# Linear attention's front: the order of the first head's convolutions and key matrices, and where the second head's keys are projected

## The chip, the cores and the metric

The kernel runs on the 8 cores of one Trainium2 chip. Each core has its own part of the batch (2 of 16 sequences) and works without the others; there is no collective. The metric is the device time of the slowest core, in microseconds (us). The engines are named as in the profile: PE (TensorE; PEld its weight loads), DVE (VectorE), ACT (ScalarE), POOL (GpSimd) and SP (SyncE, which here only issues DMAs).

## What is computed

Two transformer layers, each with a post-normalization after its attention and after its feed-forward part. The input is 16 sequences of 256 tokens with 256 features. The change touches only the third of the four stages:

```
x = layernorm(x + L0_attn(x))      # softmax attention, 16 heads
x = layernorm(x + L0_ffn(x))       # ternary gated feed-forward
x = layernorm(x + L1_attn(x))      # gated delta rule: the linear attention of this text
x = layernorm(x + L1_ffn(x))       # 4-bit gated feed-forward
```

The linear attention has 16 key heads of 128 features, each with 2 value heads of 128, all in float32:

```
qkv = einsum('bsh,ch->bcs', x, W_qkv)
qkv = silu(causal depthwise convolution over 4 tokens of qkv)
q, k, v per head;  q = l2norm(q) / sqrt(128);  k = l2norm(k)
g = -exp(A_log) * softplus(a + dt_bias);  beta = sigmoid(b)
def step(state, (q_t, k_t, v_t, g_t, beta_t)):
    state = state * exp(g_t)
    delta = (v_t - state @ k_t) * beta_t
    state = state + outer(k_t, delta)
    return state, state @ q_t
y = norm_w * rmsnorm(y) * silu(z);  out = y @ W_out
```

## The kernel before, in words

**Heads and steps.** `linear_attention` loops over the 16 key heads. Per core a head is worked on for 2 sequences x 2 value heads, as four blocks of 128 columns; each sequence of 256 tokens is two chunks of 128. Instead of a scan over tokens the kernel inverts, for each block and chunk, the triangular matrix "identity plus decayed key products". The inverse is built in seven levels (`LEVELS`), each with a product to the left (`level_left`), a mask on DVE (`mask`) and two products to the right (`level_right`). The order on every engine is written out by hand: `front()`, then `step(n)` for n = 0 to 15, then `drain()`. In `step(n)`, `now` is head n, whose inverse is built; `ahead` is head n+1, which is projected, convolved and turned into matrices in the same step; `solving` and `output` are heads n-1 and n-2; `later` is head n+2. In step 0 there is no head that is solving or output, so step 0 holds less work.

**What a head goes through.** `project` (L1698) multiplies the head's weights by the activations: six products (two halves by three of high and low parts) of 512 columns into one bank of PSUM for each of K, Q, V0 and V1. The banks are 4, 5, 6 and 7 (`PB`). ACT copies a bank with the last tap (`scale_out`), DVE adds the three other taps (`conv`, lags 1 to 3, L1437), ACT applies silu. POOL squares keys and queries (`square`), PE sums the squares (`sums`), ACT adds a small constant (`norm_of`), POOL raises to the power -1/2 (`rnorm`), PE spreads the keys' lengths over bank 4 (`rk_cast`), and DVE multiplies them into the keys (`unit_k`, L1454). `scan` (L1449, L1450) makes the decays, four pairs per head. `keys` (PE, L1748 and L1749) multiplies keys by keys (part 0) and keys by queries (part 1), for each of two sequences b; `matrices` (DVE, L1464) multiplies them with the decays into `delta_matrices`. For head 0 the four results lie in different banks: b = 0 in banks 4 and 5, b = 1 in banks 0 (`YB`) and 3 (`WB`). `m16` (POOL, L1180) takes part 0 of both sequences, puts ones on the diagonal and rounds to 16 bits; with that the inverse can begin: `level_left(0, 0)` waits for it. `first_t` (DVE, L1563) makes the first right-hand factor from it. `turn_v` (PE, L1733) transposes the values into banks 6 and 7, and `keep_v` (ACT, L1290, L1291) copies them out; only after that may the next head's V0 and V1 be projected into these banks.

**Weights.** `kqv_high(m)` (ACT, L1246) rounds the weights of head m to their high part, `kqv_low(m)` (POOL, L1108) subtracts it. Both need the DMA of the head's weights (`kqv_loaded`) and, for the high part, that all four projections of the head before are done. `identities` (L1048) fills part of the masks' tile `y16` with unit matrices.

**Order at the front of head 0, before.** DVE: convolutions of K and Q, scans 0 and 1, `unit_k`, scans 2 and 3, convolution of V0, the four matrices (b = 0 part 0, b = 0 part 1, b = 1 part 0, b = 1 part 1), convolution of V1. Since `m16(0)` needs part 0 of both b, it waits for three of the four (`mp_done` at 3). POOL: squares, `rnorm(0,0)`, two more unit-matrix levels, `rnorm(0,1)`, `m16(0)`, `kqv_low(1)`. PE: projections, then sums, `rk_cast` and `keys` with idle products between them. `idle` (L30) is a product whose result nobody reads; it is there only to keep PE busy. After `keys(0, 1)` come four and three idle products in front of step 0. Step 0 on PE then is: `level_left(0,0)`, five idle products, K of head 1, `level_left(0,1)`, Q of head 1, `level_right(0,1)`, `turn_v` twice, V0 and V1 of head 1, `level_left(0,2)` and so on.

## Time and profile before

| what | us |
|---|---|
| median of 3 runs | 760.11 |
| the three runs | 759.13, 760.11, 826.74 |
| the profiled execution | 759.64 |
| its span (core 6, the slowest; 751.1 to 757.9 over the cores) | 757.9 |
| PE busy | 693.6 |
| DVE busy | 584.1 |
| ACT busy | 437.9 |
| POOL busy | 377.5 |

The profile is of one execution. "Busy" is the sum of an engine's instructions; a row of the timeline gives the start of an instruction (or of several alike in a row), how long it or the group took, the engine, the line of the kernel, what it writes and reads, and in brackets how long the engine had been idle before it and whose result ended that idle time. On one engine the next instruction's start lies often up to 0.1 us ahead of the end of the one before, since the instructions overlap at their edges. The linear attention begins at about 115 us; its front and step 0 lie between 115 and 171 us.

### The profile page before, as it was taken

Reading aid. Unit: us, or ns where it says so; the run is one execution under the profiler, and the core shown is the slowest. Engines: PE = TensorE matmul, PEld = TensorE weight load, DVE = VectorE, ACT = ScalarE, POOL = GpSimd, SP = SyncE. Lnnn points to the kernel's source line nnn. Section 1 sums busy time; section 2 is a strip of 40 time slices with the busy share of each in tenths; the row PEclk is TensorE's granted clock in tenths of the full one; section 3 lists DMA queues with packets and bytes.
Section 4 is the critical chain, followed back from the end, with each engine's and each line's share of the span. In section 5 each row is a group of like instructions: output and inputs, shape, how many; then the busy total and the mean of one; then the engine's idle time right before and its main releaser. Section 6 shows DMA issues by size and latency. Waiting matters only on the chain. (4 is left out here: it accounts for less than half of the span.)

```text
span 757.9 us, 16226 instructions; the slowest of 8 cores (751.1 to 757.9 us)
## 1 busy us (share of the span) xinstructions
PE 693.6 (92%) x6272; PEld 597.2 (79%) x6272; DVE 584.1 (77%) x1098; ACT 437.9 (58%) x989; POOL 377.5 (50%) x373
## 2 busy tenths in 40 slices
PE   5997898779899999999999999999999988879996
PEld 4765687668788888888888888888888877768885
DVE  2694356788898898989989899898988974466554
ACT  2352544447777676766767767667766656424542
POOL 2353535325456564574745647465564552327440
PEclk9999999979999999999999999999999999989998
DMA  8700002120303303032030311303122005800000
GB/s 249 243 5 2 1 0 60 43 57 15 86 11 75 70 17 85 2 85 60 27 85 2 85 34 52 85 1 85 19 69 46 22 20 81 115 0 1 2 1 28
DMA packets 22987, 38.36 MB, mean 51 GB/s; under 512 B 4800, under 2 KB 11008, under 8 KB 22144
## 3 DMA queue, kind: packets, MB, share of 16 engines
q1 hardware_dynamic: 22912, 37.34, 20.0%
q8 instruction: 50, 0.82, 0.5%
q14 instruction: 25, 0.20, 0.1%
HBM read 36.74 MB, written 0.59 MB: 49 GB/s over the span
## 5 line engine op out<-in xcount | busy, mean ns | idle before, releaser
L1437 DVE SCALAR_TENSOR_TENSOR conv_out<-delta_banks,taps_head,conv_out 128x510 f32<-128x510 f32 (+2 forms) x192 | 139.4, 739 | 4.4 <-ACT conv_out L1241 2.5
L1554 DVE TENSOR_TENSOR y<-delta_banks,c_level 128x512 f16<-128x512 f32 x112 | 77.4, 691 | 26.4 <-PE delta_banks L1821 24.4
L1139 POOL TENSOR_TENSOR y_cols_low<-XT,y_cols_high 128x1024 fp32r<-128x1024 f32 x14 | 33.2, 2368 | 81.9 <-ACT y_cols_high L1265 81.9
L1464 DVE TENSOR_TENSOR delta_matrices<-delta_banks,decay 128x768 f32<-128x768 f32 x64 | 58.2, 953 | 17.7 <-PE delta_banks L1749 16.4
L1337 ACT ACTIVATE x<-delta_banks 128x512 f16<-128x512 f32 x80 | 47.7, 596 | 21.1 <-PE delta_banks L1839 21.0
L1241 ACT ACTIVATE conv_out<-delta_banks,taps_head 128x512 f32<-128x512 f32 x64 | 43.9, 686 | 24.6 <-PE delta_banks L1707 24.6
L1707 PE MATMUL delta_banks<-XT_high,w_kqv_high 128*128 128x512 f32 x128 | 55.0, 430 | 1.0 <-ACT v_rows L1291 0.7
L1838 PEld LDWEIGHTS delta_banks<-y,t 128*128 128x128 f16 x640 | 42.1, 98 | 16.0 <-issue 8.3
L1449 DVE TENSOR_TENSOR_SCAN decay<-decays_spread,decay_seeds 128x256 f32<-128x256 f32 x60 | 54.7, 911 | 0.0
L1342 ACT ACTIVATE t<-delta_banks 128x512 f16<-128x512 f32 x80 | 48.2, 602 | 11.1 <-PE delta_banks L1839 11.1
L1838 PE MATMUL delta_banks<-y,t 128*128 128x64 f16 x640 | 49.3, 194 | 4.4 <-DVE y L1554 4.0
L1707 PE MATMUL delta_banks<-XT_high,w_kqv_low 128*128 128x512 f32 x128 | 50.7, 396 | 0.0
L1278 ACT ACTIVATE conv_out<-conv_out 128x512 f32<-128x512 f32 x64 | 41.2, 644 | 16.4 <-DVE conv_out L1437 16.2
L1707 PE MATMUL delta_banks<-XT_low,w_kqv_high 128*128 128x512 f32 x128 | 50.7, 396 | 0.0
L1839 PE MATMUL delta_banks<-t,y 128*128 128x64 f16 x640 | 48.8, 193 | 0.0
L1180 POOL TENSOR_SCALAR_AFFINE_SELECT m<-delta_matrices 128x512 f16<-128x512 f32 x32 | 19.6, 636 | 58.6 <-DVE delta_matrices L1464 58.6
L1123 POOL TENSOR_TENSOR qk_squares<-conv_out 128x512 f32<-128x512 f32 x32 | 33.3, 1040 | 27.6 <-ACT conv_out L1278 27.6
L1870 PE MATMUL delta_banks<-w_solved,delta_matrices 128*128 128x128 f32 x256 | 36.5, 285 | 10.6 <-DVE w_solved L1576 10.6
L1131 POOL TENSOR_TENSOR qk_rnorm<-qk_norm,c_mhalf 128x4 f32<-128x4 f32 x32 | 33.6, 1050 | 21.5 <-ACT qk_norm L1282 21.5
L1870 PEld LDWEIGHTS delta_banks<-w_solved,delta_matrices 128*128 128x128 f32 x256 | 31.1, 191 | 14.1 <-DVE w_solved L1576 14.0
L1839 PEld LDWEIGHTS delta_banks<-t,y 128*128 128x128 f16 x640 | 41.2, 98 | 0.2
L1766 PE MATMUL delta_banks<-w_out_high,y_cols_high 128*128 128x256 f32 x128 | 38.0, 297 | 3.4 <-issue 2.2
(256 smaller groups left out, 2256.6 us busy)
## 6 DMA issues: line engine op xcount, KB each, us to landing
w_kqv_head<-in_w_in SPq DMA_DIRECT2D x16, 512.0 KB, 7.4
decays_spread<-decay_scratch SPq DMA_DIRECT2D x15, 512.0 KB, 6.5
w_z_head<-in_w_in SPq DMA_DIRECT2D x16, 256.0 KB, 3.2
w_out_head<-in_w_out SPq DMA_DIRECT2D x16, 256.0 KB, 6.8
up_words<-in_pg SPq DMA_DIRECT2D x1, 1024.0 KB, 9.9
up_words<-in_pu SPq DMA_DIRECT2D x1, 1024.0 KB, 12.9
up_words<-in_pd SPq DMA_DIRECT2D x1, 1024.0 KB, 15.8
delta_matrices<-in_sg SPq DMA_DIRECT2D x8, 128.0 KB, 5.8
```

Of the source, the lines that this page charges most:

```text
L1241: a.activation(cv[:, ct, :], bank[:, PB[ct], :], ACT.Copy, scale=cw[:, m % 2, ct, 3:4]).then_inc(s["conv_scaled"], 1)
L1278: a.activation(cv[:, ct, :], cv[:, ct, :], ACT.Silu).then_inc(s["silu_done"], 1)
L1337: a.activation(halves(flat(X16), lv, 0), packed(bank[:, XB[0], :], lv), ACT.Copy).then_inc(s["x_kept"], 1)
L1342: a.activation(halves(flat(T16), lv, 1), packed(bank[:, XB[1], :], lv), ACT.Copy).then_inc(s["t_kept"], 1)
L1437: v.scalar_tensor_tensor(acc[:, :, lag:256], raw[:, :, 0:256 - lag], cw[:, m % 2, ct, 3 - lag:4 - lag], acc[:, :, lag:256], ALU.mult, ALU. ...
L1449: v.tensor_tensor_scan(D[:, k, 0:256], by[:, k, :], seed[:, k, 0:256], 0.0, ALU.mult, ALU.add)
L1464: v.tensor_tensor(MP2[:, m % 3, 2 * b:2 * b + 2, part, :], bank[:, keys_bank(m, b, part), 0:384].unsqueeze(1).to_broadcast([P, 2, 384]), D ...
L1554: v.tensor_tensor(Y16[:, lv, :, :].rearrange("p g (b two s) -> p g b two s", two=2, s=1 << lv)[:, :, :, 0, :], bank[:, YB, :].rearrange("p ...
L1707: ins = t.matmul(bank[:, PB[ct], :], a[:, kk, ct * P:ct * P + P], b[:, kk, :], start=kk == 0 and k == 0, stop=kk == 1 and k == 2)
L1838: t.matmul(packed(bank[:, XB[0], o:o + 64], lv), T16[:, g, blocks[k]], halves(Y, lv, 0), start=True, stop=True)
L1839: last = t.matmul(packed(bank[:, XB[1], o:o + 64], lv), Y, halves(T16[:, g, blocks[k]], lv, 1), start=True, stop=True)
L1870: last = t.matmul(bank[:, to, blocks[k]], lhs(k), rhs[:, blocks[k]], start=True, stop=True)
```

## The change

Nothing is computed that wasn't before, and nothing is left out but idle products. The order changes on four engines, for head 0 alone and for the first projections of head 1:

- DVE: all four scans stand together, the convolution of V0 ahead of `unit_k`, that of V1 behind it, and then the four matrices, now part 0 of b = 0 and b = 1 first, then part 1 of both.
- POOL: all four unit-matrix levels are filled in one copy at the start; `kqv_low(1)` stands between the two `rnorm`; `m16(0)` waits for two matrices instead of three.
- ACT: `kqv_high(1)` stands ahead of both `norm_of`; in step 0 the two `keep_v` stand ahead of `scale_out(1, Q)`.
- PE: `project(1, K)` closes the front, in place of seven idle products; in step 0 both `turn_v` and two idle products follow `level_left(0,0)`, in place of five idle products and K of head 1; `turn_v` no longer stands behind `level_right(0,1)`. `project(1, K)` now waits for one matrix of head 0 (bank 4 free), `project(1, Q)` for three (bank 5 free), instead of all four. The waits of other heads are as before.

```diff
             def m16(m):
-                pool.wait_ge(s["mp_done"], m * 4 + 3)
+                pool.wait_ge(s["mp_done"], m * 4 + 3 if m else 2)
...
# POOL, front
-                identities(g, 3, 5)
+                identities(g, 3, LEVELS).then_inc(s["filled"], 1)
                 seeds(0)
                 square(0, 0)
                 square(0, 1)
                 rnorm(0, 0)
-                identities(g, 5, LEVELS).then_inc(s["filled"], 1)
+                kqv_low(1)
                 rnorm(0, 1)
                 m16(0)
-                kqv_low(1)
...
# ACT, front
                 decays.scalar_rows(act)
+                kqv_high(1)
                 norm_of(0, 0)
                 scale_out(0, V1)
                 norm_of(0, 1)
-                kqv_high(1)
...
# ACT, step
-                ahead(scale_out, Q)
                 if n == 0:
                     now(keep_v, 0)
                     now(keep_v, 1)
+                ahead(scale_out, Q)
...
# DVE, front
-                scan(0, 0)
-                scan(0, 1)
-                unit_k(0)
-                scan(0, 2)
-                scan(0, 3)
+                for k in range(4):
+                    scan(0, k)
                 for lag in (1, 2, 3):
                     conv(0, V0, lag)
-                matrices(0, 0)
-                matrices(0, 1)
+                unit_k(0)
                 for lag in (1, 2, 3):
                     conv(0, V1, lag)
+                for part in range(2):
+                    for b in range(2):
+                        matrices(0, b, (part,))
...
# PE, project
-                    pe.wait_ge(s["mp_done"], m * 4)
+                    pe.wait_ge(s["mp_done"], m * 4 if m > 1 else 1 + 2 * ct)
...
# PE, front
                 for b in range(2):
                     keys(0, b)
-                pe.wait_ge(s["scanned"], 4)
-                idle(XB[0], 4)
-                pe.wait_ge(s["mp_done"], 3)
-                idle(XB[0], 3)
+                project(1, K)
...
# PE, step
                 now(level_left, 0)
-                if n == 0:
-                    idle(XB[0], 5)
-                ahead(project, K)
+                if n:
+                    ahead(project, K)
+                else:
+                    now(turn_v, 0)
+                    now(turn_v, 1)
+                    idle(XB[0], 2)
                 now(level_left, 1)
                 solving(first, 0)
                 ahead(project, Q)
                 now(level_right, 1)
                 solving(residual, 0)
-                if n == 0:
-                    now(turn_v, 0)
-                    now(turn_v, 1)
                 ahead(project, V0)
```

On PE, at the end of the front and the start of step 0, this stands before: the last two products of `keys(0, 1)`, the seven idle products (L30), `level_left(0,0)` (L1821), five idle products and the first three of the six products that project K of head 1 (L1707).

```order
L1748 MATMUL delta_banks<-conv_out,k_unit 128x256
L1749 MATMUL delta_banks<-conv_out,k_unit 128x128
L30 MATMUL delta_banks<-XT_high 128x512 x7
L1821 MATMUL delta_banks<-ident,m 128x64 x8
L30 MATMUL delta_banks<-XT_high 128x512 x5
L1707 MATMUL delta_banks<-XT_high,w_kqv_high 128x512
L1707 MATMUL delta_banks<-XT_low,w_kqv_high 128x512
L1707 MATMUL delta_banks<-XT_high,w_kqv_low 128x512
```

On PE at the same place, after the change (L1746 and L1747 are `keys`, L1705 `project`, L1819 `level_left`, L1731 `turn_v`):

```order
L1747 MATMUL delta_banks<-conv_out,k_unit 128x128
L1705 MATMUL delta_banks<-XT_high,w_kqv_high 128x512
L1705 MATMUL delta_banks<-XT_low,w_kqv_high 128x512
L1705 MATMUL delta_banks<-XT_high,w_kqv_low 128x512
L1705 MATMUL delta_banks<-XT_high,w_kqv_high 128x512
L1705 MATMUL delta_banks<-XT_low,w_kqv_high 128x512
L1705 MATMUL delta_banks<-XT_high,w_kqv_low 128x512
L1819 MATMUL delta_banks<-ident,m 128x64 x8
L1731 MATMUL delta_banks<-c_ident,conv_out 128x128 x8
L30 MATMUL delta_banks<-XT_high 128x512 x2
L1819 MATMUL delta_banks<-y,m 128x64 x8
```

The six products of K moved from behind `level_left(0,0)` to the place of the seven idle products, and the transposes of the values moved up between the first two levels.

On DVE, at the end of the front before: the last scan (L1450; `unit_k` stands four rows further up), the convolution of V0 (L1437), the four matrices (L1464), the convolution of V1, and the first mask of step 0 (L1554).

```order
L1450 SCALAR_TENSOR_TENSOR decay<-delta_banks,decay_seeds 128x128
L1437 SCALAR_TENSOR_TENSOR conv_out<-delta_banks,taps_head,conv_out 128x2x255
L1437 SCALAR_TENSOR_TENSOR conv_out<-delta_banks,taps_head,conv_out 128x2x254
L1437 SCALAR_TENSOR_TENSOR conv_out<-delta_banks,taps_head,conv_out 128x2x253
L1464 TENSOR_TENSOR delta_matrices<-delta_banks,decay 128x2x384 x4
L1437 SCALAR_TENSOR_TENSOR conv_out<-delta_banks,taps_head,conv_out 128x2x255
L1437 SCALAR_TENSOR_TENSOR conv_out<-delta_banks,taps_head,conv_out 128x2x254
L1437 SCALAR_TENSOR_TENSOR conv_out<-delta_banks,taps_head,conv_out 128x2x253
L1554 TENSOR_TENSOR y<-delta_banks,c_level 128x512
```

On DVE from `unit_k` (L1453) to the first mask (L1553), after the change:

```order
L1453 TENSOR_TENSOR k_unit<-delta_banks,conv_out 128x512
L1436 SCALAR_TENSOR_TENSOR conv_out<-delta_banks,taps_head,conv_out 128x2x255
L1436 SCALAR_TENSOR_TENSOR conv_out<-delta_banks,taps_head,conv_out 128x2x254
L1436 SCALAR_TENSOR_TENSOR conv_out<-delta_banks,taps_head,conv_out 128x2x253
L1463 TENSOR_TENSOR delta_matrices<-delta_banks,decay 128x2x384 x4
L1553 TENSOR_TENSOR y<-delta_banks,c_level 128x512
```

Two pairs of scans and one convolution (three instructions) moved from behind `unit_k` to in front of it, and the convolution of V1 from behind the matrices to ahead of them.

## Rows read from the trace of the kernel before

**Rows 1.** The page's first part: busy us, share of the span, instructions.
```profile
PE 693.6 (92%) x6272; PEld 597.2 (79%) x6272; DVE 584.1 (77%) x1098; ACT 437.9 (58%) x989; POOL 377.5 (50%) x373
```
**Rows 2.** Timeline of DVE on core 6: `first_t` of heads 2 and 15.
```profile
201.97 0.68 DVE L1563 TENSOR_TENSOR t<-m,pair_columns 128x1024 f16<-128x1024 f16 x1
...
619.08 0.68 DVE L1563 TENSOR_TENSOR t<-m,pair_columns 128x1024 f16<-128x1024 f16 x1
```
**Rows 3.** Timeline of DVE on core 7: `first_t` of heads 0 and 15.
```profile
136.21 0.68 DVE L1563 TENSOR_TENSOR t<-m,pair_columns 128x1024 f16<-128x1024 f16 x1
...
614.15 0.68 DVE L1563 TENSOR_TENSOR t<-m,pair_columns 128x1024 f16<-128x1024 f16 x1
```
**Rows 4.** Timeline of PE on core 6, 133 to 151 us.
```profile
133.54 0.38 PE L1749 MATMUL delta_banks<-conv_out,k_unit 128*128 128x128 f32 x2
...
137.65 0.96 PE L30 MATMUL delta_banks<-XT_high 128*128 128x512 f32 x3 [2.79 <-DVE delta_matrices L1464]
139.02 0.61 PE L1821 MATMUL delta_banks<-ident,m 128*128 128x64 f16 x8 [0.41 <-POOL m L1180]
...
143.71 0.48 PE L1707 MATMUL delta_banks<-XT_high,w_kqv_high 128*128 128x512 f32 x1
...
145.20 0.20 PE L1838 MATMUL delta_banks<-y,t 128*128 128x64 f16 x1
...
145.69 1.07 PE L1733 MATMUL delta_banks<-c_ident,conv_out 128*128 128x128 f32 x8
147.50 0.50 PE L1707 MATMUL delta_banks<-XT_high,w_kqv_high 128*128 128x512 f32 x1 [0.74 <-ACT v_rows L1291]
...
150.41 0.41 PE L1821 MATMUL delta_banks<-x,m 128*128 128x64 f16 x8
```
**Rows 5.** Timeline of DVE on core 6, 130 to 152 us.
```profile
130.30 0.69 DVE L1454 TENSOR_TENSOR k_unit<-delta_banks,conv_out 128x512 f32<-128x512 f32 x1 [4.24 <-PE delta_banks L1723]
...
134.92 3.54 DVE L1464 TENSOR_TENSOR delta_matrices<-delta_banks,decay 128x768 f32<-128x768 f32 x4
...
140.59 0.73 DVE L1554 TENSOR_TENSOR y<-delta_banks,c_level 128x512 f16<-128x512 f32 x1
141.22 0.68 DVE L1563 TENSOR_TENSOR t<-m,pair_columns 128x1024 f16<-128x1024 f16 x1
143.91 0.69 DVE L1554 TENSOR_TENSOR y<-delta_banks,c_level 128x512 f16<-128x512 f32 x1 [2.02 <-PE delta_banks L1821]
...
144.52 4.52 DVE L1437 SCALAR_TENSOR_TENSOR conv_out<-delta_banks,taps_head,conv_out 128x510 f32<-128x510 f32 x6
150.56 0.75 DVE L1437 SCALAR_TENSOR_TENSOR conv_out<-delta_banks,taps_head,conv_out 128x510 f32<-128x510 f32 x1 [1.52 <-ACT conv_out L1241]
151.22 0.68 DVE L1554 TENSOR_TENSOR y<-delta_banks,c_level 128x512 f16<-128x512 f32 x1
```
**Rows 6.** Timeline of POOL on core 6, 122 to 141 us.
```profile
122.18 0.19 POOL L1097 COPY neg_beta_cols<-neg_beta_all 128x8 f32<-128x8 f32 x1 [3.25 <-DVE neg_beta_all L911]
...
128.85 1.89 POOL L1048 COPY y<-ident 128x2048 f16<-128x2048 f16 x1
...
137.74 1.23 POOL L1180 TENSOR_SCALAR_AFFINE_SELECT m<-delta_matrices 128x512 f16<-128x512 f32 x2 [6.02 <-DVE delta_matrices L1464]
138.94 2.38 POOL L1108 TENSOR_TENSOR w_kqv_low<-w_kqv_head,w_kqv_high 128x1024 fp32r<-128x1024 f32 x1
```
**Rows 7.** Timeline of ACT on core 6, 127 to 149 us.
```profile
127.55 0.26 ACT L1282 ACTIVATE qk_norm<-delta_banks,c_eps 128x4 f32<-128x4 f32 x1 [2.15 <-PE delta_banks L1715]
...
129.30 1.05 ACT L1246 ACTIVATE w_kqv_high<-w_kqv_head 128x1024 fp32r<-128x1024 f32 x1
...
148.33 0.61 ACT L1337 ACTIVATE x<-delta_banks 128x512 f16<-128x512 f32 x1
```
**Rows 8.** Busy us by stretch of core 6: PE, PEld, DVE, ACT, POOL, granted clock, DMA.
```profile
139.00:143.00 4.00, 3.98 (x18) 3.22 (x19) 2.82 (x5) 0.63 (x1) 3.92 (x4) 0.57 0.11 12
...
160.00:170.00 10.00, 8.68 (x59) 7.68 (x60) 6.42 (x11) 2.46 (x6) 0.02 (x1) 0.51 0.46 106
```

More of the change, by code:

```diff
@@ L1454, in unit_k, with matrices @@
                 v.tensor_tensor(kn[:, :], bank[:, PB[K], :], cv[:, K, :], ALU.mult).then_inc(s["k_unit"], 1)
-            def matrices(m, b):
+            def matrices(m, b, parts=(0, 1)):
                 dve.wait_ge(s["kk_done"], m * 2 + b + 1)
-                if b == 0:
+                if b == 0 and 0 in parts:
                     dve.wait_ge(s["scanned"], m * 4 + 4)
@@ L1462, in matrices @@
                         dve.wait_ge(s["o_done"], (m - 2) * 2)
-                for part in range(2):
+                for part in parts:
                     v.tensor_tensor(MP2[:, m % 3, 2 * b:2 * b + 2, part, :], bank[:, keys_bank(m, b, part), 0:384].unsqueeze(1).to_broadcast([P, 2, 384]),
```

## The prediction, made before the changed kernel was run

> **What bounds the kernel now.** I read the page's first part, then the starts of one instruction per step on two cores, then the timelines of PE, DVE, POOL and ACT from 115 to 172 us, and last the granted clock of that stretch. The page has PE busy for 92% of the span and DVE for 77% [rows 1], so over the whole run PE bounds. In the loop it does so without a break: on core 6 `first_t` of head 2 starts at 201.97 and that of head 15 at 619.08 [rows 2], 13 steps in 417.1 us, 32.1 us each. The change doesn't touch those steps. It can win only before them: in the front and in step 0, where the rows show engines that wait for each other.
>
> What is won there arrives at the end. Core 7 starts `first_t` of head 0 at 136.21 and that of head 15 at 614.15 [rows 3], 477.9 us later; core 6 starts them at 141.22 [rows 5] and 619.08 [rows 2], 477.9 us later as well. A head start of 5.0 us is kept to the hundredth through 15 steps. So each microsecond by which step 1 begins earlier counts in full.
>
> In the front the chain runs, on core 6: `unit_k` at 130.30, after DVE had idled 4.24 us for the keys' lengths [rows 5]; `keys` until 133.92, the start of 133.54 and 0.38 [rows 4]; the four matrices from 134.92, the convolution of V0 standing between [rows 5]; `m16` at 137.74 [rows 6]; `level_left(0,0)` at 139.02 [rows 4]; the first mask only at 140.59, since the convolution of V1 stands ahead of it [rows 5]. PE meanwhile waits 2.79 us and then runs idle products [rows 4]. In step 0 DVE waits 2.02 us for `level_left(0,1)`, which stands behind the five idle products and K, and 1.52 us for ACT's copy of V0 [rows 5]; V0 is late because `turn_v` and a wait of 0.74 us for the kept values stand ahead of its projection at 147.50 [rows 4].
>
> **The change, part by part.** All times are for core 6, worked forward from the rows.
>
> Up to `unit_k` nothing that it waits for moves. DVE takes two pairs of scans and the convolution of V0 into its idle 4.24 us. The scans take about as long as the place they leave: they and V0's convolution fill most of the 4.62 us between `unit_k` and the first matrix (134.92 - 130.30, less 0.6 for `unit_k` itself: 4.0 us). 4.0 is under 4.24, so `unit_k` stays at 130.30; the cover that is left is 0.2 us. ACT's `kqv_high(1)` of 1.05 us goes into ACT's idle 2.15 us ahead of `norm_of` [rows 7]: nothing. POOL's larger copy adds 1.89 us at the start, where POOL idles 3.25 us before the seeds [rows 6]: nothing. `kqv_low(1)`, 2.38 us, takes the place of a copy of 1.89 us that started at 128.85 [rows 6]; it ends at 131.2, long before K needs it, and `rnorm(0,1)` moves back by 0.5 us with nobody near waiting for it.
>
> DVE then does the convolution of V1: a convolution of three taps is half of 4.52 us [rows 5], 2.26 us, from 130.9 to 133.15. The first matrix needs `keys(0,0)`, long done; the second needs `keys(0,1)`, done at 133.92. One matrix is 3.54 / 4 = 0.89 us [rows 5], so both part 0 are ready at about 134.93. Before, the third ended at 134.92 + 3 x 0.885 = 137.58 and POOL began 0.16 us later. Now `m16` begins at 135.1 (before 137.74, **2.6 us earlier**), ends at 136.3, and `level_left(0,0)` starts at 136.4 instead of 139.02.
>
> PE has K of head 1 to do meanwhile: bank 4 is free with the first matrix at 134.0, six products cost 1.4 us, done at 135.8. So K is out of step 0's way and costs nothing, and PE's wait for `m16` is 0.6 us where it was 2.79 and 0.41 [rows 4].
>
> `level_left(0,0)` takes 0.41 us at full clock (it took 0.61 in the slow stretch, and the one at 150.41 took 0.41 [rows 4]), so the first mask starts at about 136.8 instead of 140.59 [rows 5]: **3.8 us earlier**. `first_t` starts 0.63 later and ends at 138.1. DVE's last matrix ends at 136.6, so it isn't in the way.
>
> PE goes on from 136.6 with both `turn_v`, 1.0 us at this spacing (the values' silu is done at about 133.8), and two idle products, 0.5 us, and comes to `level_left(0,1)` at 138.05; its mask was ready at 137.5. DVE's second mask starts at 138.5 instead of 143.91. Of the wait of 2.02 us **0.4 us is left**. PE needs 145.20 - 143.71 = 1.49 us for Q [rows 4] and comes to `level_right(0,1)` at 139.8 (before 145.20), takes 145.69 - 145.20 = 0.49 for it, and, as `turn_v` is gone and the values are kept by 138.8, projects V0 at 140.3 instead of 147.50. V0 and V1 take 150.41 - 147.50 = 2.91 us: `level_left(0,2)` at 143.2 instead of 150.41, 7.2 us earlier.
>
> DVE has the K and Q convolutions, 4.5 us, from 139.1 to 143.6. V0's bank is full at 141.9. ACT has before its copy of V0 two operations of `keep_x`, a silu and one `keep_t`, each as the 0.61 of [rows 7] with a spacing of 0.5, from 140.4 on, so the copy ends at 143.2. DVE is the later one: its wait of **1.52 us goes whole**, with 0.35 us to spare. The third mask starts at 144.2 instead of 151.22 [rows 5].
>
> The sum: 3.8 + (2.02 - 0.4) + 1.52 = 6.9 us; by the two starts 151.22 - 144.2 = 7.0. I take 7.0. From there to the end of step 0 the four engines have the same instructions in the same order with the same distances, as POOL's and ACT's work for head 1 moved by about the same 7 us. The profiled execution was 759.64 us; 759.64 - 7.0 = 752.6. The median of the runs shown, 760.11, is 0.06% above it, less than their own spread.
>
> **A clock that changes.** PE ran at its lower clock (1.2 GHz) in parts of the front: the granted clock is 0.57 from 139 to 143, right after the wait of 2.79 us [rows 4, 8], and the first idle products and K ran slow there. That stretch should go, since PE's longest wait at the place falls to 0.6 us; what it cost is already within the starts compared above. A second slow stretch, 0.51 from 160 to 170 us [rows 8], follows a sparser part of step 0 that the change doesn't fill; I leave it, moved by 7 us. The Trainium skill, TensorE: Matmul & The Clock Gate, section "HAM oscillation — how this bites in real kernels", says that gaps between bursts of products put the array back to half rate, so that the next burst runs slow. The trace agrees where it shows a gap of 2.79 us with 0.57 behind it. By that rule taking out ten idle products (twelve go, two come) could speak against the change; that is the third rival.
>
> **Rivals.**
> *1. The second slow stretch goes or shrinks.* From 160 to 170 us PE is busy 8.68 us at 0.51 [rows 8]. At full clock it would need 4.3 us less, of which DVE, busy 6.42 of the 10 us, leaves at least 1.8 us on the path (half of the 3.6 in which DVE idles). Between these I take 2.8: 759.64 - 7.0 - 2.8 = 749.8. For it: the phase of everything changes by 7 us. Against it: all instructions before that stretch keep their distances.
> *2. The waits inside step 0 come back.* The margin on ACT's copy of V0 is 0.35 us, that of DVE ahead of `unit_k` 0.2 us. If DVE still waits for PE and ACT as before, only the start of the first mask is won: 759.64 - 3.8 = 755.8. For it: two thin margins, and POOL, ACT and DVE all get more work within the same few microseconds. Against it: PE arrives with V0 1.7 us before DVE wants it.
> *3. Slower: the lower clock through the projections.* If without the idle products PE falls to 1.2 GHz at the end of `keys` and stays there until V1 is projected, the PE work from 136.4 to 143.2, which has no slack, takes twice its 6.8 us, and K another 1.4 us, of which its gap of 0.6 hides some: 0.8. That is 7.6 against 7.0 won: 760.2, and with the next level's products at the lower clock 760.7. It decides from the point at which the clock is low for over 6.2 us of that work. For it: the clock did fall in this place before. Against it: it fell after 2.79 us of waiting, and by the times above PE is now busy from the keys' products to V1's but for about 0.8 us.
> *4. The change does little of what it says.* If a wait on the keys' lengths or on a weight load held the new order back at the front, `unit_k` would move back as much as `m16` gains: 759.6. ACT would take the rounding of the next head's weights at 125.4 (127.55 - 2.15), 3.9 us before the old 129.30 [rows 7]; no row shows that the weights are there by then, and none that they are late.
>
> **How the numbers follow.** Forecast (5.5 to 8.2 won) 0.70; rival 1 0.10; rival 2 0.13; rival 3 0.04; rival 4 0.03. The forecast's own range is 751.4 to 754.1, and with the 1 us by which single runs differ 751 to 755. The range that should hold 8 in 10 takes in most of rival 1 and most of rival 2: 749.6 to 755.9. A measurement of this kernel tells about 2% from no change, which is 15.2 us. No case reaches that on either side: faster by over 2% 0.01, within 2% 0.98, slower 0.01.
>
> **What the changed profile would show.** Right: `unit_k` still at about 130.3; `m16` at 135.1 and `level_left(0,0)` at 136.4; the first mask straight behind it; K of head 1 between `keys` and `level_left(0,0)`; a granted clock of 1.00 from 130 to 145; V0's projection at 140.3; no wait of DVE before V0's convolution; `first_t` of head 15 at 612.1 instead of 619.08. Wrong: `unit_k` late (the scans were too long for the gap), a wait of DVE for ACT's copy of V0, or a clock below 1.00 while Q and V are projected. A step length other than 32.1 us would say that the gain isn't carried.

## The result, and the profile after

The changed kernel took 753.27 us (median of five runs, the lowest 753.05), the kernel before 760.6. The ratio is 0.9904 with a 95% interval of 0.9876 to 0.9933. A second measurement on one chip gave 753.12 and 0.9911 (0.9897 to 0.9925). Now and then the cores of one die run at a lower clock (mean granted clock 0.80 to 0.82 instead of 0.98 in the run of 821.54 us), which makes an execution some per cent longer (821.54 and 798.27 of these five, 826.74 before); the ratios, and the medians of the experiments below, leave such executions out. So the change takes off some 7 us, under 1%: a gain that is clear of the intervals, but smaller than the 2% that the prediction took for the least difference that a measurement tells. Forecast were 752.6 and 7.0 us.

The slowest core of the profiled execution (753.27 us) is core 3, with a span of 751.6. It answers to core 6 before, since `unit_k` starts at 130.48 on the one and at 130.30 on the other. The page's first part, beside [rows 1]:

```profile
PE 690.3 (92%) x6262; PEld 594.8 (79%) x6262; DVE 584.4 (78%) x1098; ACT 438.0 (58%) x989; POOL 376.9 (50%) x372
```

PE has ten instructions less and 3.3 us less busy time. POOL has one less, since it fills the unit matrices in one copy instead of two; DVE and ACT do the same work. DVE from 127 to 149 us, beside [rows 5] (timeline; start, us, engine, line, what it does, and in brackets the idle time before it and who ended it):

```profile
127.95 2.29 DVE L1436 SCALAR_TENSOR_TENSOR conv_out<-delta_banks,taps_head,conv_out 128x510 f32<-128x510 f32 x3
130.48 0.69 DVE L1453 TENSOR_TENSOR k_unit<-delta_banks,conv_out 128x512 f32<-128x512 f32 x1 [0.23 <-PE delta_banks L1721]
131.09 2.30 DVE L1436 SCALAR_TENSOR_TENSOR conv_out<-delta_banks,taps_head,conv_out 128x510 f32<-128x510 f32 x3
133.30 3.54 DVE L1463 TENSOR_TENSOR delta_matrices<-delta_banks,decay 128x768 f32<-128x768 f32 x4
137.00 0.74 DVE L1553 TENSOR_TENSOR y<-delta_banks,c_level 128x512 f16<-128x512 f32 x1
137.63 0.83 DVE L1562 TENSOR_TENSOR t<-m,pair_columns 128x1024 f16<-128x1024 f16 x1
138.63 0.69 DVE L1553 TENSOR_TENSOR y<-delta_banks,c_level 128x512 f16<-128x512 f32 x1 [0.16 <-PE delta_banks L1819]
139.23 5.17 DVE L1436 SCALAR_TENSOR_TENSOR conv_out<-delta_banks,taps_head,conv_out 128x510 f32<-128x510 f32 x7
144.32 0.68 DVE L1553 TENSOR_TENSOR y<-delta_banks,c_level 128x512 f16<-128x512 f32 x1
```

The wait of 4.24 us before `unit_k` is down to 0.23, that of 2.02 before the second mask to 0.16, and that of 1.52 before V0's convolution is gone: the seven convolutions now stand in one row. PE from 133 to 143 us, beside [rows 4]:

```profile
133.73 0.38 PE L1747 MATMUL delta_banks<-conv_out,k_unit 128*128 128x128 f32 x2
134.40 0.47 PE L1705 MATMUL delta_banks<-XT_high,w_kqv_high 128*128 128x512 f32 x1 [0.29 <-DVE delta_matrices L1463]
...
136.55 0.41 PE L1819 MATMUL delta_banks<-ident,m 128*128 128x64 f16 x8 [0.52 <-POOL m L1180]
136.79 1.07 PE L1731 MATMUL delta_banks<-c_ident,conv_out 128*128 128x128 f32 x8
...
138.42 0.48 PE L1705 MATMUL delta_banks<-XT_high,w_kqv_high 128*128 128x512 f32 x1
...
139.91 0.20 PE L1836 MATMUL delta_banks<-y,t 128*128 128x64 f16 x1
...
140.39 0.47 PE L1705 MATMUL delta_banks<-XT_high,w_kqv_high 128*128 128x512 f32 x1
...
143.28 0.41 PE L1819 MATMUL delta_banks<-x,m 128*128 128x64 f16 x8
```

`level_left(0,0)` took 0.61 us before and takes 0.41 now, as PE has its full clock here (1.00 in the windows below); V0 of head 1 starts at 140.39 instead of 147.50. POOL and ACT, beside [rows 6, 7]:

```profile
129.05 2.38 POOL L1108 TENSOR_TENSOR w_kqv_low<-w_kqv_head,w_kqv_high 128x1024 fp32r<-128x1024 f32 x1
131.39 1.00 POOL L1131 TENSOR_TENSOR qk_rnorm<-qk_norm,c_mhalf 128x4 f32<-128x4 f32 x1
135.27 1.23 POOL L1180 TENSOR_SCALAR_AFFINE_SELECT m<-delta_matrices 128x512 f16<-128x512 f32 x2 [2.87 <-DVE delta_matrices L1463]
...
136.70 1.22 POOL L1101 TENSOR_SCALAR_AFFINE_SELECT decay_seeds<-neg_beta_cols 128x512 f32<-128x512 f32 x2
```
```profile
125.67 1.06 ACT L1245 ACTIVATE w_kqv_high<-w_kqv_head 128x1024 fp32r<-128x1024 f32 x1
127.73 0.26 ACT L1281 ACTIVATE qk_norm<-delta_banks,c_eps 128x4 f32<-128x4 f32 x1 [1.00 <-PE delta_banks L1713]
...
142.69 0.69 ACT L1240 ACTIVATE conv_out<-delta_banks,taps_head 128x512 f32<-128x512 f32 x1
```

The granted clock stands in the last column but two. On core 3, beside [rows 8]:

```profile
130.00:145.00 15.00, 13.50 (x105) 10.48 (x102) 14.24 (x21) 8.03 (x14) 7.58 (x11) 1.00 0.54 89
145.00:150.00 5.00, 3.32 (x59) 3.00 (x60) 4.93 (x11) 4.09 (x10) 3.48 (x3) 0.96 0.01 2
150.00:163.00 13.00, 9.75 (x71) 8.26 (x71) 9.02 (x15) 2.94 (x6) 0.50 (x1) 0.50 0.30 23
```

and on core 0 of the same execution:

```profile
150.00:157.00 7.00, 5.14 (x48) 4.40 (x48) 5.38 (x10) 1.73 (x4) 0.00 (x0) 0.54 0.14 18
157.00:163.00 6.00, 4.89 (x46) 4.11 (x46) 4.01 (x6) 3.51 (x7) 2.90 (x4) 1.00 0.87 158
```

The slow stretch in the front is gone. The second one isn't the same on all cores: on core 3 it lasts to 163 us, on core 0 only to 157. What that means for the work shows in the second group of `keys` of head 1 (the rows L1746 for b = 1), which is at full speed on core 0 and slow on core 3:

```profile
157.38 0.70 PE L1746 MATMUL delta_banks<-k_unit 128*128 128x256 f32 x2
```
```profile
159.51 1.20 PE L1746 MATMUL delta_banks<-k_unit 128*128 128x256 f32 x2
```

**A measure that doesn't depend on the core.** `unit_k` starts anywhere between 124.7 and 130.8 us, by core and execution, and this spread is there before the front: DVE's reciprocal at L911, ahead of head 0's convolutions, starts 9.12 to 9.14 us before `unit_k` on every core of both executions. From `unit_k` on the cores agree to 0.03 us as long as PE's clock is full. So the experiments are read as distances from the start of `unit_k` to that of another instruction on the same core; each is a difference of two starts in the timelines, given for all eight cores:

| kernel | `m16` | third mask of step 0 | `first_t` of head 1 |
|---|---|---|---|
| before | 7.44 | 20.53 to 21.06, median 20.77 | 41.88 to 42.59, median 41.98 |
| after | 4.78 | 13.84 | 33.98 to 35.47, median 34.58 |
| after, second measurement | 4.78 | 13.85 | 34.05 to 35.49, median 35.27 |

The third mask is earlier by 6.9 us. `first_t` of head 1 is earlier by 6.7 to 7.4 in the median.

### The profile page after: what moved, and what is told of

It reads as the page before. It is cut to its first block and busy times, and to the rows that moved or that the text cites. A ratio compares the mean times of both kernels' runs of the same rounds, so it can differ in the third digit from the quotient of the medians.

```text
span 751.6 us, 16205 instructions; the slowest of 8 cores (745.3 to 751.6 us)
## 1 busy us (share of the span) xinstructions
PE 690.3 (92%) x6262; PEld 594.8 (79%) x6262; DVE 584.4 (78%) x1098; ACT 438.0 (58%) x989; POOL 376.9 (50%) x372
## 5 line engine op out<-in xcount | busy, mean ns | idle before, releaser
L1553 DVE TENSOR_TENSOR y<-delta_banks,c_level 128x512 f16<-128x512 f32 x112 | 77.4, 691 | 25.2 <-PE delta_banks L1819 23.1
L1705 PE MATMUL delta_banks<-XT_high,w_kqv_high 128*128 128x512 f32 x128 | 54.8, 428 | 0.6 <-PEq L540 0.3
L1705 PE MATMUL delta_banks<-XT_high,w_kqv_low 128*128 128x512 f32 x128 | 50.7, 396 | 0.0
L1705 PE MATMUL delta_banks<-XT_low,w_kqv_high 128*128 128x512 f32 x128 | 50.5, 395 | 0.0
```

Of the source, the lines that this page charges most:

```text
L1553: v.tensor_tensor(Y16[:, lv, :, :].rearrange("p g (b two s) -> p g b two s", two=2, s=1 << lv)[:, :, :, 0, :], bank[:, YB, :].rearrange("p ...
L1705: ins = t.matmul(bank[:, PB[ct], :], a[:, kk, ct * P:ct * P + P], b[:, kk, :], start=kk == 0 and k == 0, stop=kk == 1 and k == 2)
```

## The experiments

### DVE's new order alone

The changed kernel with PE's old order and ACT's old place of `keep_v`; POOL's new order and ACT's early `kqv_high(1)` stay:

```diff
+                ahead(scale_out, Q)
                 if n == 0:
                     now(keep_v, 0)
                     now(keep_v, 1)
-                ahead(scale_out, Q)
...
-                project(1, K)
+                pe.wait_ge(s["scanned"], 4)
+                idle(XB[0], 4)
+                pe.wait_ge(s["mp_done"], 2)
+                idle(XB[0], 3)
...
-                if n:
-                    ahead(project, K)
-                else:
-                    now(turn_v, 0)
-                    now(turn_v, 1)
-                    idle(XB[0], 2)
+                if n == 0:
+                    idle(XB[0], 5)
+                ahead(project, K)
...
                 solving(residual, 0)
+                if n == 0:
+                    now(turn_v, 0)
+                    now(turn_v, 1)
                 ahead(project, V0)
```

> The changed kernel with PE's order of before (seven idle products in the front, five and K of head 1 behind the first level, the transposes of the values behind level_right(0,1)) and ACT's old place of keep_v. Counted from unit_k of head 0 on the same core: before, m16 starts at +7.44, the third mask of step 0 at +20.8 (median), first_t of head 1 at +42.0; after, +4.78, +13.84 and +34.6 (34.0 to 35.5). Theory (the gain is 3.8 us of earlier start on DVE and 3.1 us of waits inside step 0, and the waits hang on PE's order): m16 +4.8, third mask about +16.1, first_t of head 1 about +37.2, so the time lies 4.5 to 5 us under before. Rival (DVE's new order alone carries the gain, PE's order only fills idle time): third mask +13.9, first_t of head 1 as after. Second rival (without PE's order DVE's waits stay whole): third mask +17.1, gain 3.8.

Measured: `m16` +4.79, third mask +16.71 on every core, `first_t` of head 1 +37.96 (median, expected +37.2); median 754.88 us, ratio 0.9916 (0.9885 to 0.9946). The timeline of DVE (core 2) shows both waits inside step 0 still there:

```profile
139.85 0.69 DVE L1553 TENSOR_TENSOR y<-delta_banks,c_level 128x512 f16<-128x512 f32 x1 [1.43 <-PE delta_banks L1819]
140.46 4.52 DVE L1436 SCALAR_TENSOR_TENSOR conv_out<-delta_banks,taps_head,conv_out 128x510 f32<-128x510 f32 x6
146.48 0.75 DVE L1436 SCALAR_TENSOR_TENSOR conv_out<-delta_banks,taps_head,conv_out 128x510 f32<-128x510 f32 x1 [1.50 <-ACT conv_out L1240]
```

The first rival falls: DVE's order gives 4.1 us at the third mask (20.77 - 16.71), not all of it. The value lies between the theory (+16.1) and the second rival (+17.1). The 0.6 us that the theory missed is ACT's queue: V0's bank is full at 145.1, but ACT, with two operations of `keep_x`, a silu and a `keep_t` in front, copies it at 145.73. `keep_v` stands late in that queue because it waits for PE's late transposes, 0.27 us at 142.29, and not because of its place behind the copy of Q.

### PE's new order alone

The changed kernel with DVE's old order, `m16` waiting for three matrices, and the projection of Q for four; ACT's swap and POOL's order are the new ones:

```diff
-                pool.wait_ge(s["mp_done"], m * 4 + 3 if m else 2)
+                pool.wait_ge(s["mp_done"], m * 4 + 3)
...
+                scan(0, 0)
+                scan(0, 1)
+                unit_k(0)
+                scan(0, 2)
+                scan(0, 3)
+                for lag in (1, 2, 3):
+                    conv(0, V0, lag)
+                matrices(0, 0)
+                matrices(0, 1)
+                for lag in (1, 2, 3):
+                    conv(0, V1, lag)
...
-                    pe.wait_ge(s["mp_done"], m * 4 if m > 1 else 1 + 2 * ct)
+                    pe.wait_ge(s["mp_done"], m * 4 if m > 1 else (1, 4)[ct])
```

> The changed kernel with DVE's order of before (convolution of V1 behind the four matrices, both parts of one sequence first, scans 2 and 3 behind unit_k), m16 waiting for three matrices and Q of head 1 for four. Theory: m16 at +7.4 as before, the values' transposes now wait for the silu of V1, level_left(0,1) about 0.6 us earlier than before, V0 of head 1 about 2.3 us earlier, third mask about +18.7, first_t of head 1 about +40.0: 2 us gained. Together with the run on DVE's order the two halves should give about the whole 7 us. Rival (the halves only work together): third mask +20.8, nothing gained, because turn_v in front of the second level holds it back.

Measured: `m16` +7.44; the third mask +18.64 on two cores and +19.95 to +20.11 on six; `first_t` of head 1 +40.18 (median, expected +40.0); median 756.6 us, ratio 0.9932 (0.9892 to 0.9972). The two cores fit the theory to 0.1 us. On the other six PE's clock was low while it turned the values or in the products right behind. PE of core 0:

```profile
132.49 0.47 PE L1706 MATMUL delta_banks<-XT_high,w_kqv_high 128*128 128x512 f32 x1 [2.08 <-DVE delta_matrices L1463]
...
135.51 0.41 PE L1820 MATMUL delta_banks<-ident,m 128*128 128x64 f16 x8 [1.38 <-POOL m L1180]
137.88 1.91 PE L1732 MATMUL delta_banks<-c_ident,conv_out 128*128 128x128 f32 x8 [1.95 <-ACT conv_out L1277]
139.44 1.20 PE L30 MATMUL delta_banks<-XT_high 128*128 128x512 f32 x2
```

The transposes take 1.91 us instead of 1.07, the two idle products 1.20 instead of 0.71, behind three gaps of 2.08, 1.38 and 1.95 us. On the two other cores the slow stretch fell on K of head 1 instead, right behind the first of these gaps. Here is core 3:

```profile
135.90 0.76 PE L1706 MATMUL delta_banks<-XT_high,w_kqv_high 128*128 128x512 f32 x1 [2.08 <-DVE delta_matrices L1463]
```

Those products had time to spare, so it cost nothing. At the third mask the two halves don't add up: 4.1 + 0.8 (or 2.1) against 6.9. PE's order and ACT's swap together are worth 2.9 us (16.71 - 13.84) behind DVE's new order, and 0.8 us (2.1 where the slow stretch costs nothing) behind the old one. The times can't show this. By medians the two runs lie 5.4 and 3.7 us under before, more than their distances at `first_t` of head 1 give (4.0 and 1.8), but the intervals reach from 4.1 to 8.7 and from 2.1 to 8.2 us.

### ACT's swap undone

```diff
+                ahead(scale_out, Q)
                 if n == 0:
                     now(keep_v, 0)
                     now(keep_v, 1)
-                ahead(scale_out, Q)
```

> The changed kernel with only ACT's swap undone: keep_v again behind the copy of Q of head 1. Theory (V0's bank is freed by keep_v, and the ACT queue has no more than 0.35 us to spare ahead of DVE's convolution of V0): V0 of head 1 starts about 1.4 us later, ACT's copy of V0 about 1.6 us later, third mask about +15.1 against +13.84, first_t of head 1 1.3 us later than after. Rival (DVE has slack there and the swap is only tidiness): third mask +13.84.

Measured: third mask +15.06. ACT's copy of V0 came at 143.23 on core 1, and DVE waited 1.13 us for it:

```profile
144.00 0.75 DVE L1436 SCALAR_TENSOR_TENSOR conv_out<-delta_banks,taps_head,conv_out 128x510 f32<-128x510 f32 x1 [1.13 <-ACT conv_out L1240]
```

So the swap of two lines is worth 1.2 us, and the thin margin of ACT's queue is real. At `first_t` of head 1, however, the kernel stands at +35.22, only 0.6 us behind the first median of after and level with the second: the slow stretch ended sooner in this execution on all cores. Against those cores of after on which it ended soon as well, at +34.0 to +34.1, the kernel is 1.1 to 1.2 us behind. Its single time, 752.33, isn't above that of after either. Differences of 1 us are seen at the third mask and not in the time.

### The matrices in the old order

```diff
-                pool.wait_ge(s["mp_done"], m * 4 + 3 if m else 2)
+                pool.wait_ge(s["mp_done"], m * 4 + 3)
...
-                for part in range(2):
-                    for b in range(2):
-                        matrices(0, b, (part,))
+                matrices(0, 0)
+                matrices(0, 1)
```

> The changed kernel with the four matrices of head 0 in the old order (both parts of one sequence, then of the other) and m16 waiting for three. Theory: one matrix of 0.89 us stands ahead of m16, which starts at +5.65, third mask at +14.7, so that this part of the change is worth 0.9 us. Rival (it is hidden behind PE's K of head 1): third mask at +13.84.

Measured: `m16` +5.65, third mask +14.71 on every core. As expected, key matrices first are worth one matrix, 0.87 us.

### The convolution of V0 behind `unit_k`

```diff
-                for lag in (1, 2, 3):
-                    conv(0, V0, lag)
                 unit_k(0)
+                for lag in (1, 2, 3):
+                    conv(0, V0, lag)
```

> The changed kernel with the convolution of V0 behind unit_k instead of ahead of it, all four scans still ahead. Theory: the matrices come 2.2 us later, m16 at +7.0, and the third mask at +16.1 on cores where the clock holds. PE then waits about 2.4 us between keys and K of head 1; behind such a gap of 2.08 us (the run with PE's new order alone) six of eight cores lost another 1.3 to 1.5 us at the lower clock, so +17.3 to +17.6 on most cores. Rival (DVE's idle time before unit_k wasn't worth filling, as something else is late by then): third mask under +15.

Measured: `m16` +7.00, third mask +16.06 on every core: the convolution in the wait is worth 2.2 us, as expected. The second half of the expectation was wrong. PE waited longer here than in the run on PE's order,

```profile
136.94 0.47 PE L1705 MATMUL delta_banks<-XT_high,w_kqv_high 128*128 128x512 f32 x1 [2.51 <-DVE delta_matrices L1463]
...
139.09 0.41 PE L1819 MATMUL delta_banks<-ident,m 128*128 128x64 f16 x8 [0.53 <-POOL m L1180]
```

and yet the clock was 1.00 on all cores until 145 us, and no core lost the 1.3 to 1.5 us. So the length of the gap doesn't decide it: behind a gap of 2.51 us in the same place the clock stayed full on eight cores, behind one of 2.08 us it fell on two of eight in the run with PE's order alone, and behind a wait of 2.79 us before the change it fell on all.

### A later start

The changed kernel with 12 idle products more ahead of `level_left(0,0)`:

```diff
                 project(1, K)
+                idle(XB[0], 12)
```

> The changed kernel with 12 idle products more between K of head 1 and level_left(0,0), which then starts 2.2 us later (12 x 0.235 us less the gap of 0.5 to 0.65). Theory (what step 0 starts late ends late by the same, and nothing later takes it up): third mask at +16.0, the 14 steps from first_t of head 1 to that of head 15 take 446.8 us as before, 29.6 us for the first and 32.1 for the rest. Rival (there is slack in step 0): third mask at less than +15.

Measured: third mask +15.88 to +15.92, 2.06 us behind after. `first_t` of head 1 stands at +36.12 to +37.53, and from there to head 15 it takes 446.6 to 447.0 us over the eight cores. There is no slack in step 0, and the later steps take nothing up. The single time was 752.11, again not above after: the slowest core's time depends also on the end of the kernel, see below.

### The front without idle products

```diff
-                idle(WB, 4)
                 sums(0, 0)
-                idle(WB, 3)
                 sums(0, 1)
-                idle(WB, 3)
                 rk_cast(0)
-                idle(WB, 2)
...
-                    idle(XB[0], 2)
```

> The changed kernel without its 14 idle products in the front and step 0 (four, three, three and two between sums, lengths and keys; two behind the values' transposes). Theory of the lower clock (rival 3 of the prediction, as the run with PE's new order alone showed a clock of 0.6 to 0.9 behind a gap of 2.08 us): PE is busy for under half of 125.5 to 131, the clock falls there, the eight products of keys take about 5.4 instead of 2.7 us, m16 starts at +6.5 to +8 and the third mask at +15 or later. Rival (the idle products do nothing here): m16 at +4.8, third mask at +13.8 and unit_k itself at most 0.3 us earlier, since DVE's convolution of V0 ends only then.

Measured: it depends on the core. On four cores the clock held, `m16` stands at +4.78 and the third mask at +13.59, 0.25 us earlier than after. On the other four `m16` stands at +6.07 to +6.44 and the third mask at +14.87 to +15.25. The windows of one core of each kind, cores 2 and 0, with the clock as the last number but two:

```profile
130.00:134.00 4.00, 2.84 (x13) 2.56 (x14) 3.93 (x6) 1.26 (x2) 1.70 (x2) 0.82 0.65 91
134.00:138.00 4.00, 3.30 (x19) 2.42 (x18) 2.81 (x4) 0.69 (x1) 1.44 (x4) 0.75 0.91 239
```
```profile
130.00:134.00 4.00, 3.71 (x21) 3.16 (x21) 3.93 (x6) 0.63 (x1) 0.50 (x2) 1.00 0.74 84
```

The keys' products then run slow, and DVE waits for them between the first and second matrix:

```profile
133.24 0.95 DVE L1463 TENSOR_TENSOR delta_matrices<-delta_banks,decay 128x768 f32<-128x768 f32 x1
135.38 2.69 DVE L1463 TENSOR_TENSOR delta_matrices<-delta_banks,decay 128x768 f32<-128x768 f32 x3 [1.19 <-PE delta_banks L1747]
```

Both expectations hold, each on half of the cores. At the third mask the idle products that the change keeps save 1.0 to 1.4 us against after on four cores and cost 0.25 on the other four. Little of that is left at `first_t` of head 1: there the kernel without them stands at +33.73 to +35.48, after at +33.98 to +35.49. The four cores that lost time in the front all had the short second stretch (20.2 us from the third mask), two of the other four the long one (21.6). The time, 753.01 us (median) with a ratio of 0.9892 (0.9867 to 0.9918), doesn't tell the kernel from after either, so whether these idle products are worth having is open.

### The clock kept in step 0

17 idle products more, in step 0 alone, at the five places where PE waits:

```diff
+                if n == 0:
+                    idle(WB, 3)
                 now(level_right, 3)
...
+                if n == 0:
+                    idle(WB, 2)
                 now(level_left, 4)
...
+                if n == 0:
+                    idle(WB, 6)
                 now(level_right, 4)
...
+                if n == 0:
+                    idle(WB, 4)
                 now(level_left, 5)
...
+                if n == 0:
+                    idle(WB, 2)
                 now(level_left, 6)
```

> The changed kernel with 17 idle products more in step 0 alone, into PE's waits: 3 before level_right(0,3), 2 before level_left(0,4), 6 before level_right(0,4), 4 before level_left(0,5), 2 before level_left(0,6). After, the granted clock falls to 0.50 between about 150 and 157 to 163 us, and first_t of head 1 stands at +34.0 on four cores, +35.1 to +35.5 on the other four. Theory (the slow stretch costs 1.4 us for each keys group at the lower clock): clock 1.00 throughout, first_t of head 1 at about +32.7 on all cores, 2 to 3 us less than after. Rival (the clock falls although PE is busy, or the slow products are hidden behind DVE): +34 to +35.5 as after. Second rival (the idle products get in the way of the levels): third mask unchanged, first_t of head 1 later than +35.5.

> The changed kernel with the 17 idle products of step 0 that kept the clock at 1.00, once more, on one chip with the run of the changed kernel. First_t of head 1 at +32.5 on every core. Theory: the 1.5 to 3.0 us by which step 0 is shorter reach the end, as a later start by 2.1 us did: 1.5 to 3 us under the changed kernel, ratio to before 0.986 to 0.989. Rival (the time depends on another core's early stages or on the drain, so the gain of step 0 is lost in the slowest core): same time as the changed kernel.

Measured: `first_t` of head 1 at +32.48 to +32.52 on all cores in both runs, third mask unchanged. The windows of core 4, first run:

```profile
145.00:150.00 5.00, 4.38 (x50) 3.19 (x46) 4.96 (x8) 2.23 (x5) 2.19 (x1) 1.00 0.00 0
150.00:157.00 7.00, 6.02 (x66) 4.90 (x65) 5.82 (x10) 2.47 (x5) 0.00 (x0) 1.00 0.23 48
```

The keys' products of head 1 take 0.68 us where they took 1.20 (the first pair, after on core 3, then here):

```profile
154.64 1.20 PE L1746 MATMUL delta_banks<-k_unit 128*128 128x256 f32 x2
```
```profile
150.76 0.68 PE L1746 MATMUL delta_banks<-k_unit 128*128 128x256 f32 x2
```

So the slow stretch cost 1.5 to 3.0 us by core (34.0 to 35.5 less 32.5), and both rivals fall. In time: 749.99 and 749.1 us (medians), ratios 0.9868 (0.977 to 0.9966) and 0.9857 (0.9837 to 0.9877). The first interval alone wouldn't tell this version from after. On the chip where both ran, after took 753.12 (ratio 0.9911, 0.9897 to 0.9925): the version with the clock kept is 4.0 us faster, where the theory allowed 1.5 to 3, and the two intervals of that chip don't touch. It beats both kernels.

The same 17 idle products in the kernel before, with nothing of the change:

> The kernel before with the same 17 idle products in step 0 as in the run that kept the clock, and nothing of the change. In that run the third mask stood at +13.84 and first_t of head 1 at +32.50 from unit_k, 18.66 us apart, at a granted clock of 1.00. Theory (the slow stretch and the reordering are two separate costs that add): third mask at about +20.8 as before, first_t of head 1 at +39.4 on all cores instead of +41.9 to +42.6, 2.5 us gained. Rival (the stretch is slow because of what happens before the third mask, so in the old order the clock falls anyway): first_t of head 1 at +41 to +42.5.

Measured: third mask +20.40 to +20.95 as before, `first_t` of head 1 at +38.95 to +39.50, 18.55 us behind it on every core (18.66 in the changed kernel); median 755.5 us, ratio 0.994 (0.9921 to 0.996). The slow stretch is a cost of its own, 2.6 to 3.0 us in the old order, and adds to the change.

### The changed kernel once more

> The changed kernel once more, on one chip with the next run, for a tighter interval. Third mask of step 0 at +13.84 from unit_k on every core, first_t of head 1 at +34.0 to +35.5, time 0.99 of before: 7 us less (6 to 8).

Measured as in the table above: the third mask, `first_t` of head 1 (+34.05 to +35.49) and the time as expected. The ratio's interval is narrower than the first one, 5.7 to 7.8 us.

## Why the prediction came out as it did

**The start of the first mask, 3.8 us.** Borne out. `m16` is earlier by 2.66 us counted from `unit_k` (forecast 2.6), and the first mask stands at 137.00, 6.52 behind `unit_k`; before it was 140.59 - 130.30 = 10.29 behind [rows 5]. That is 3.77. The runs price two of its parts: V0's convolution in the wait 2.2 us, the order of the matrices 0.87. The rest, some 0.7 us for the scans and the place of V1's convolution, wasn't tried alone.

**The cover ahead of `unit_k`, 0.2 us.** Measured 0.23. ACT's rounding and POOL's larger copy (3.59 us in place of 1.88 at that place) were hidden as forecast.

**The wait of 2.02 us.** 0.16 is left where 0.4 was forecast. A small miss: `first_t` took 0.83 us, not 0.68, while POOL made the next head's seeds, so it filled 0.15 us of the wait that I had left open.

**The wait of 1.52 us.** Gone whole. The copy of V0 ends at 143.38 (142.69 and 0.69) and DVE comes to it at about 143.7, so the margin is near the forecast 0.35 us. It hangs on ACT's swap: undo that and DVE waits 1.13 us. The sum to the third mask was 6.9 or 7.0; measured 6.93 (20.77 - 13.84) in the medians, where the cores before differ by 0.5 us with the place of their first slow stretch.

**The second slow stretch, "moved by 7 us".** This step missed. The prediction had the same instructions keep the same distances to the end of step 0. They didn't on all cores: from the third mask to `first_t` of head 1 it was 21.1 to 21.5 us before; after, 20.1 to 20.3 on four cores and 21.2 to 21.6 on four, in the second measurement 20.2 on three. Where the clock came back before the second group of keys, step 0 is shorter by 1.4 us. The rows of the second `keys` above, 0.70 us on core 0 and 1.20 on core 3, show the two cases. What decides between them on a core stays open. This belongs to rival 1, which happened in part: its price of 2.8 us for the whole stretch was near the 3.0 measured at most, but the change alone brought half of that on four of eight cores and, in the second measurement, on three. It hardly showed in the time, because the slowest core, 3, was one on which the stretch was long.

**The gain is carried to the end.** "Kept to the hundredth" in the prediction was too strong: by its own rows core 7 is 5.01 us ahead of core 6 at the first `first_t` and 4.93 at the last. Over all cores the way from `first_t` of head 1 to that of head 15 takes 446.7 to 447.1 us before and 446.8 to 447.0 after. `first_t` of head 15 stands at 612.72 on core 3 where `unit_k` is 0.18 later than on core 6 before; forecast was 612.1. Of the difference of 0.6 us, 0.2 is the later `unit_k`; the other 0.4 is that core 3 came from `unit_k` to `first_t` of head 1 in 35.47 us where core 6 had needed 42.05, 6.6 less and not 7.0: from the third mask to `first_t` it took 21.63 us, core 6 before 21.13. The step length is 32.1 us as before.

**The slower rival (the clock through the projections).** It didn't happen: 1.00 from 130 to 145 us. But its mechanism is real: it appeared in the run of PE's order alone (1.3 to 1.5 us on six cores) and in the front without idle products (1.3 to 1.7 us on four, against the other four). Its price in the prediction, 7.6 us, was far too high, as it took all of the PE work to run slow; in these two runs the stretch was short and fell on only part of that work. The Trainium skill, TensorE: Matmul & The Clock Gate, section "HAM oscillation — how this bites in real kernels", says that gaps between bursts bring the half rate. The run that filled the gaps of step 0 agrees, 1.00 instead of 0.50. The runs with a gap of 2.51 us and a clock of 1.00 on eight cores, and one of 2.08 us with 0.50 behind it on two, show that the length of one gap doesn't say whether it does.

**Rival 2 and rival 4.** Rival 2 (waits come back) is what undoing ACT's swap, or PE's order and the swap together, gives: 1.2 and 2.9 us. The margins were thin, 0.23 us ahead of `unit_k` and some 0.3 at ACT's copy. Rival 4 fell: `kqv_high(1)` ran at 125.67, and `unit_k` didn't move.

**What stays open.** Why `unit_k` starts up to 6 us apart on different cores, and so why runs of one kernel differ, isn't known. From `first_t` of head 1 to the end of the span it took 585.6 us on the slowest cores of before and after (757.9 - 172.35, 751.6 - 165.95) and 583.9 on core 7 before. The difference lies behind `first_t` of head 15 (138.8 and 137.0 us to the end). From 668 to 680 us core 7 has one stretch at a lower clock, and core 6 is low from 676 to 680 as well (0.71 against 1.00). So the time holds two things that the change doesn't touch, the start of the front and this end, and single times can't rank kernels 1 or 2 us apart. They also account for the version with the clock kept, by its profiled execution: its slowest core had a span 3.8 us shorter than that of after on the same chip (751.7 - 747.9), 2.96 us by the distance from `unit_k` to `first_t`, 0.96 by an earlier `unit_k`, and -0.12 behind it.

## What to carry to other kernels

Where a loop is bound by one engine and starts after a front in which engines wait for each other, work the front's chain forward from the rows, instruction by instruction. A start won there kept its length through the 14 steps here, and it can be checked as a distance between two instructions on one core, far more finely than in the time. Price a reordering of several engines as a whole: PE's part alone left gaps in which 1.3 to 1.5 us went to a lower clock. And look for the stretch where TensorE waits in small pieces at a granted clock of 0.5: filling its waits with products that nobody reads took 1.5 to 3.0 us off each core here, with no change to the work.

## What the hardware showed that wasn't expected

- A slow stretch with the same instructions at the same distances differs by core and execution: 0.50 to 157 or to 163 us in one execution, worth 1.4 us.
- One PE gap of 2.51 us left the clock at 1.00 on eight cores. With a gap of 2.08 us in the same place, and further ones of 1.38 and 1.95 us behind it, the clock fell to 0.50 on all eight: on two right behind the first gap, on six at the values' transposes or just after them.
- `first_t` on VectorE has two operands from SBUF. It took 0.83 us where GpSimd's selects, which read SBUF, ran until 137.92 beside it (136.70 and 1.22), 0.29 us into it. In the run with the later start it began at 139.62, behind them, and took 0.68:

```profile
139.62 0.68 DVE L1562 TENSOR_TENSOR t<-m,pair_columns 128x1024 f16<-128x1024 f16 x1
```

The Trainium skill, SBUF — State Buffer, section "SBUF: two separate sides", describes a port pair for which VectorE (with two SBUF inputs) and GpSimd exclude each other. The 0.15 us agree with it in direction. They are less than the 0.29 us for which the two overlap, and an overlap of 0.10 us with another GpSimd operation (at 141.22 before the change, POOL busy until 141.32 [rows 5, 6]) cost nothing, 0.68. No run separates the port from another cause.
